# A Mamba block on one core: dBu products in sets of two and of four states over six PSUM banks, with one bank for y and one for the stages

## The edit

The six banks that are not y's and not the stages' become one group of four banks and one of two. The 16 states of a pass come in sets of 2, 4, 2, 4, 2 and 2: sets in the two banks and sets in the four banks by turns. A set of four states uses four row tiles of 32 time rows, each with its own bank; a set of two uses two tiles of 64 as before. The number of dBu matmuls and their size (128 columns each) stay. y has one bank, so the first sum of a pass waits for the gate of the pass before it. The stages have one bank, and some of them (the transposes of x, the dt products, some of z) borrow a bank of the two groups in a gap between sets. The positions of the stages, sums, gates and of the output projection move accordingly. The diagonals are stored and loaded per tile, in two DRAM buffers, one for each width.

```diff
@@ -40,11 +40,18 @@
 
 
 
-    LANES = 2
-    STATES = LANES
+    LANES = 4
     LR = P // LANES
-    SETS = N // STATES
-    SET_BUFS = 4 // STATES
+
+
+
+    WIDTH_OF = (2, 4, 2, 4, 2, 2)
+    FIRST = (0, 2, 6, 8, 12, 14)
+    IN_FOUR = (False, True, False, True, False, True)
+    SETS = len(WIDTH_OF)
+
+    FREED = (-2, 0, 2, 6, 8, 12)
+    KIND_NO = (0, 0, 1, 1, 2, 3)
     RS = SETS + 2
 
...
-        w_ada = diag[:].rearrange("p s k t n -> p (s k t n)")[:, 0:CC * EA * P].rearrange("p (c e) -> p c e", c=CC)
+        ident_half = sb("ident_half", [P, P // 2])
+        ident_quarter = sb("ident_quarter", [P, P // 4])
+        diag = sb("diag", [P, RS, T])
+
...
-        diag_dram = nc.dram_tensor("diag_dram", [LANES * LANE_AT], F32, kind="Internal").ap()
-
-        y_ps = [ctx.enter_context(nc.psum_tensor(f"y_ps{i}", [P, T], F32)) for i in range(2)]
-        dbu_ps = [ctx.enter_context(nc.psum_tensor(f"dbu_ps{i}", [P, STATES * T], F32)) for i in range(SET_BUFS)]
-        work_ps = [ctx.enter_context(nc.psum_tensor(f"work_ps{i}", [P, T], F32)) for i in range(2)]
+
+        ROW = {w: WIDTH_OF.count(w) * T for w in (2, 4)}
+        TILE_AT = {w: P // w * ROW[w] + P for w in (2, 4)}
+        diag_dram = {w: nc.dram_tensor(f"diag_dram{w}", [w * TILE_AT[w]], F32, kind="Internal").ap() for w in (2, 4)}
+
+        y_ps = ctx.enter_context(nc.psum_tensor("y_ps", [P, T], F32))
+        work_ps = ctx.enter_context(nc.psum_tensor("work_ps", [P, T], F32))
+        dbu_four = ctx.enter_context(nc.psum_tensor("dbu_four", [P, 4 * T], F32))
+        dbu_two = ctx.enter_context(nc.psum_tensor("dbu_two", [P, 2 * T], F32))
 
         loaded_c = sem("loaded_c")
         loaded_ada_w = [sem(f"loaded_ada_w{i}") for i in range(3)]
...
@@ -196,6 +206,20 @@
 
         def put_shared(pos, kind, j, b, lag, reader="act", pace=0.8):
             waiting.append((pos, len(waiting), kind, j, b, lag, reader, pace))
+
+
+        borrowed = {}
+
+        lent = {}
+
+        def put_borrowed(pos, kind, j, b, lag, bank, pace=0.8):
+
+            q, unit = int(pos // PASS), pos % PASS
+            s = 1 if bank < 4 else 2 if unit < 8 else 4
+            borrowed[kind, j, b] = (bank, q * PASS + (12 if s == 1 else 2 if s == 2 else 8))
+            lent.setdefault((q + 1 if s == 1 else q, s), []).append((kind, j, b))
+            put_stage(pos, kind, j, b, pace)
+            put(pos + lag, "act", kind, j, b)
 
...
             if first:
                 put(-86.6, "dve", "stats", 0, b)
@@ -272,50 +294,52 @@
                 put(front - 7, "pool", "rstd", 0, b)
                 put(front - 2.5, "act", "xh", 0, b)
             for i in range(DC):
-                put_shared(pair(i), "xt", i, b, 1.5)
+                put_borrowed(front + (8.1 if first else 2.1) + 0.6 * i, "xt", i, b, 1.5, 4 + i)
             if b + 1 < BATCHES:
-                put(pair(2), "sp", "load_x", b + 1)
+                put(front + (9.5 if first else 3.5), "sp", "load_x", b + 1)
+            for c in range(C):
+                put_shared(front + (9.9 if first else 4.6) + 4.4 * c, "in", c, b, 2.1, pace=0.9)
+            late = front + (35.1 if first else 30.1)
+            put_shared(late, "xp", 0, b, 4.4, pace=1)
+            put_shared(late + 6, "bct", 0, b, 1.2)
+            put(late + 7.4, "sp", "scatter", 0, b)
             for c in range(C):
                 if first:
-                    put_shared(pair(2 + 2 * c), "in", c, b, 3.5, pace=2)
+                    pos, bank = front + (44.1, 50.1)[c // 2], (2, 4)[c // 2] + c % 2
                 else:
-                    put_shared(front + 3.1 + 5.2 * c, "in", c, b, 3.1, pace=1.7)
-            late = front + (32.1 if first else 30.1)
-            put_shared(late, "xp", 0, b, 7.4, pace=2)
-            put_shared(late + 9, "bct", 0, b, 1.2)
-            put(late + 10.2, "sp", "scatter", 0, b)
-            for c in range(C):
-                put_shared(late + (8.4, 8.4, 13.2, 13.2)[c], "dt", c, b, 1.6 + c % 2)
-            soft = late + 17.5
+                    pos, bank = front + (40.1, 44.1)[c // 2], (4, 2)[c // 2] + c % 2
+                put_borrowed(pos, "dt", c, b, 1.6 + c % 2, bank)
+            soft = front + (53.2 if first else 47.6)
             put(soft, "act", "softplus_table")
             put(soft + 0.1, "act", "softplus", 0, b)
             put(soft + 0.2, "act", "exp_table")
             for c in range(C):
                 put(soft + 2 + 1.7 * c, "pool", "dtu", c, b)
                 put_shared(soft + 4 + 1.7 * c, "du", c, b, 1.2)
-            for k in range(KT):
-                put_shared(front + 46.2 + 4.6 * k, "z", k, b, 4, pace=2)
+            put_borrowed(front + 12.1, "z", 0, b, 2.6, 2, pace=1)
+            put_borrowed(front + 28.1, "z", 1, b, 2.6, 2, pace=1)
+            put_shared(front + (43.1 if first else 47.1), "z", 2, b, 2.6, pace=1)
+            put_borrowed(front + 60.1, "z", 3, b, 2.6, 2, pace=1)
             for s in range(SETS):
-                put(front + 48 + 0.1 * s if s < 2 else front + 50 + 2 * (s - 2) + 2, "sp", "diag", s, b)
+                put(front + (48, 48.1, 50, 52, 55, 57)[s], "sp", "diag", s, b)
 
         def silu_at(b):
-            return b * U + (15 if b == 0 else 26 if b + 1 < BATCHES else 12)
+            return b * U + (15 if b == 0 else 13 if b + 1 < BATCHES else 12)
 
         def silu(b):
             pos = silu_at(b) + 0.02
             put(pos, "act", "silu_table")
             put(pos + 0.1, "act", "silu_z", 0, b)
-            if b == 0:
-                put(pos + 0.2, "act", "exp_table")
-                pos = 28.8
+            put(pos + 0.2, "act", "exp_table")
+            if b + 1 < BATCHES:
+                pos = b * U + (31.5 if b == 0 else 26)
                 put(pos, "act", "silu_table")
-            if b + 1 < BATCHES:
                 put(pos + 0.3, "act", "silu_u", 0, b + 1)
-            put(pos + 0.4, "act", "exp_table")
+                put(pos + 0.4, "act", "exp_table")
 
         def epilogue(front, b):
             for i in range(DC):
-                put_shared(front + (9.6, 18.6)[i], "o", i, b, 8.2, "dve", pace=1.9)
+                put_shared(front + (25.5, 42.1)[i], "o", i, b, 4.8, "dve", pace=1.1)
 
         first_prologue()
         for b in range(BATCHES):
...
+                    put(2 * g + 2 + SUM_LAG + (1.3 if j == 0 else 0), "pe", "sum", b, c, j)
                     put(2 * g + 2, "pool" if g < G - 1 else "dve", "prod", b, c, j)
                     for n in range(2):
                         i = 2 * g + n
                         put(i, "dve", "scan", b, c, j, n)
                         put(i - RA + 1 if i >= RA else -70 + i, "act", "exp", b, c, j, n)
                 for s in range(SETS):
-                    no = q * SETS + s
-                    put(STATES * (no - SET_BUFS + 1) + 0.05 if no >= SET_BUFS else -3 + 0.1 * no, "pe", "dbu", b, c, s)
-                done = max((q + 1) * PASS + SUM_LAG + (2.9 if q < BATCHES * C - 1 else 1.4), silu_at(b) + 3)
+                    if q == 0 and s < 2:
+                        pos = -3 + 0.1 * s
+                    else:
+                        pos = q * PASS + FREED[s] + (2.85 if (q, s) in lent and s > 1 else 0.05)
+                    put(pos, "pe", "dbu", b, c, s)
+                done = max((q + 1) * PASS + SUM_LAG + (2 if q < BATCHES * C - 1 else 1.4), silu_at(b) + 3)
                 put(done, "dve", "gate", b, c)
-                if b < last or c < C - 2:
+                if q < BATCHES * C - 1:
...
+            put(UNITS + (-7.1 + 1.1 * c if c < C - 1 else SUM_LAG + 5), "pe", "o", 0, last, c)
+            put(UNITS + (-3.8 + 1.1 * c if c < C - 1 else SUM_LAG + 5.1), "pe", "o", 1, last, c)
         for i in range(DC):
             put(UNITS + 20 + i, "dve", "o", i, last)
             put(UNITS + 20 + i, "sp", "o", i, last)
-        free = [-80, -80]
...
-        own = {("xt", 0): work_ps[0][:], ("xt", 1): work_ps[1][:], ("in", 0): y_ps[0][:], ("in", 1): y_ps[1][:],
-               ("in", 2): spare[0], ("in", 3): spare[1], ("z", 0): spare[3], ("xp", 0): work_ps[0][:],
...
+
+        def sort_bc(eng, turned):
+            turned = turned.rearrange("p (k n) -> p k n", k=KT)
+            for rows, lo, hi, step in ((bc_rows[4][:], 2, 14, 6), (bc_rows[2][:, 0:2], 0, 12, 6), (bc_rows[2][:, 2:4], 12, 16, 2)):
+                op = eng(rows, turned[:, :, lo:hi].rearrange("p k (s n) -> p s k n", n=step)[:, :, :, 0:rows.shape[-1]])
+            op.then_inc(taken["bct"], 1)
 
         def stored_diag(s, r):
-            return bass.AP(diag_dram.tensor, r * LANE_AT + s * T, [[ROW, LR], [1, T]])
...
+                    pe.wait_ge(scan_done, borrowed[kind, j, b][1])
+                elif b == last and (kind, j) in (("o", 1), ("yt", C - 1)):
+                    pe.wait_ge(scan_done, UNITS - PASS + FREED[5])
                 was = previous[kind, j, b]
                 if first and was is not None:
                     if was == ("xp", 0, 0):
...
@@ -692,46 +733,51 @@
                     b, c = what[1:]
```

(112 more changed lines are left out.)

79 lines of the change are left out of this document (37 added, 42 removed).

## What the kernel has to compute

```python
# xn = layernorm(x) * (1 + scale) + shift;  x_in, z = xn @ in_proj_w.T;  u = silu(conv4(x_in))
# dt_r, B, C = split(u @ x_proj_w.T);  dt = softplus(dt_r @ dt_proj_w.T + dt_proj_b);  A = -exp(A_log)
def step(h, inp):                       # h: (batch, 512 channels, 16 states)
    dt_t, B_t, C_t, u_t = inp
    dA = jnp.exp(dt_t[:, :, None] * A)
    h = h * dA + (dt_t * u_t)[:, :, None] * B_t[:, None, :]
    y = jnp.einsum('bdn,bn->bd', h, C_t)
    return (h, y)
# y = (y + u * D_param) * silu(z);  out = x + gate * (y @ out_proj_w.T)
```

## The kernel as it stood

| | |
|---|---|
| time, median of 3 | 439.78 us (439.4 to 439.9) |
| the profiled execution's own time | 439.47 us |
| its span in the profile | 437.6 us |
| TensorE matmul busy | 417.5 us (95%) |
| TensorE weight load busy | 305.6 us (70%) |
| VectorE busy | 360.5 us (82%) |
| ScalarE busy | 297.4 us (68%) |
| GpSimd busy | 340.4 us (78%) |

### One profiled run, no edit

One profiled execution on the slowest core, in us unless ns is written; L12 is line 12 of the kernel. 1 busy time (PEld: TensorE's weight loads), 2 busy tenths in 40 slices (PEclk: granted clock), 3 DMA queues, 4 the chain that ended last, 5 costly groups with the idle time before them and its releaser, 6 DMA issues.

```text
span 437.6 us, 8976 instructions
## 1 busy us (share of the span) xinstructions
PE 417.5 (95%) x3604; PEld 305.6 (70%) x3604; DVE 360.5 (82%) x385; ACT 297.4 (68%) x425; POOL 340.4 (78%) x176
## 2 busy tenths in 40 slices
PE   8998799879999999999999999999999999999995
PEld 5545576657777767667777766667877777788774
DVE  3469778998786889898886889898877898899974
ACT  3459978596897654596888754487896677467520
POOL 2014976889799976789899986679889998799970
PEclk9999899999999999999999999999999999999999
DMA  7509610000266700020255700020245800010001
GB/s 265 203 3 334 244 49 0 1 2 5 17 208 196 211 1 18 9 73 3 9 172 185 220 0 1 25 72 1 8 117 197 264 3 25 25 49 2 1 0 49
DMA packets 29177, 35.80 MB, mean 82 GB/s; under 512 B 15184, under 2 KB 18000, under 8 KB 29136
## 3 DMA queue, kind: packets, MB, share of 16 engines
q1 hardware_dynamic: 29136, 35.23, 25.9%
HBM read 30.80 MB, written 4.42 MB: 80 GB/s over the span
## 4 chain that ended last, share of the span: by engine, by line
PE 82%; DVE 7%; ACT 5%; issue 4%; POOL 1%; DVEq 0%; POOLq 0%; ACTq 0%
PE dbu_ps L716 27%; PE y_ps L734 25%; PE work_ps L675 5%; PE work_ps L637 5%; DVE h L971 4%; PE work_ps L633 4%; PE work_ps L642 4%; DVE u L934 2%; PE work_ps L658 2%; PE work_ps L666 2%; PE work_ps L583 1%; PE work_ps L670 1%; POOL prod L554 1%; PE work_ps L626 1%; ACT d_a L872 1%
## 5 line engine op out<-in xcount | busy, mean ns | idle before, releaser
L554 POOL TENSOR_TENSOR prod<-h,c_rep 128x1024 f32<-128x1024 f32 x127 | 299.0, 2370 | 57.4 <-DVE h L971 55.6
L971 DVE TENSOR_TENSOR_SCAN h<-d_a,dbu_ps 128x512 f32<-128x512 f32 x256 | 296.6, 1205 | 48.0 <-PE dbu_ps L716 44.8
L872 ACT ACTIVATE d_a<-dt,a_neg 128x512 f32<-128x512 f32 x256 | 175.9, 718 | 59.1 <-DVE h L971 58.6
L716 PEld LDWEIGHTS dbu_ps<-diag,dtu_rows 64*128 64x128 f32 x2048 | 125.8, 188 | 58.6 <-issue 38.3
L716 PE MATMUL dbu_ps<-diag,dtu_rows 64*128 64x128 f32 x2048 | 149.0, 285 | 6.7 <-DVE h L971 5.6
L734 PE MATMUL y_ps<-ident,prod 128*128 128x128 f32 x1024 | 138.3, 279 | 0.0
L734 PEld LDWEIGHTS y_ps<-ident,prod 128*128 128x128 f32 x1024 | 112.7, 142 | 23.7 <-issue 12.1
L675 PE MATMUL work_ps<-yg_cols,w_out 128*128 128x512 f32 x64 | 33.0, 602 | 2.0 <-ACT yg_cols L854 2.0
L637 PE MATMUL work_ps<-w_z,xn 128*128 128x512 f32 x60 | 30.9, 605 | 0.7 <-ACT dt L840 0.7
L934 DVE SCALAR_TENSOR_TENSOR u<-work_ps,vec,u 128x511 f32<-128x511 f32 (+2 forms) x36 | 26.5, 737 | 5.9 <-ACT u L821 5.6
L633 PE MATMUL work_ps<-xn,w_x 128*128 128x512 f32 x48 | 25.5, 612 | 0.8 <-DVE u L934 0.8
(11 more groups left out here) (103 smaller groups left out, 264.1 us busy)
## 6 DMA issues: line engine op xcount, KB each, us to landing
c_rep<-c_dram SPq DMA_DIRECT2D x32, 512.0 KB, 4.7
diag<-diag_dram SPq DMA_DIRECT2D x48, 128.0 KB, 3.8
x_sb<-in_x_rows SPq DMA_DIRECT2D x4, 512.0 KB, 3.7
xt_sb<-in_x_cols SPq DMA_DIRECT2D x4, 512.0 KB, 3.4
diag_dram<-diag SPq DMA_DIRECT2D x16, 128.0 KB, 7.5
out_cols<-xt_sb SPq DMA_DIRECT2D x8, 256.0 KB, 2.0
diag<-in_ada_w SPq DMA_DIRECT2D x3, 512.0 KB, 6.9
w_x<-in_in_x_w SPq DMA_DIRECT2D x1, 512.0 KB, 7.3
```

The source lines that it names most:

```text
L554: nc.gpsimd.tensor_tensor(prod[:, g % RP].rearrange("p n t -> p (n t)"), h[:, g % RH].rearrange("p n t -> p (n t)"), c_rep[:, j, :], ALU.m ...
L716: op = nc.tensor.matmul(bank[:, k * P:(k + 1) * P], lhsT=rows[lane, k, :], rhs=diag[lane, (b * SETS + j) % RS, k].rearrange("p t n -> p (t ...
L872: nc.scalar.activation(d_a[:, i % RA, :], dt[:, q % RT, :], ACT.Exp, scale=a_neg[:, a_col:a_col + 1]).then_inc(da_ready, 1)
L971: nc.vector.tensor_tensor_scan(h[:, g % RH, n, :], d_a[:, i % RA, :], dbu, 0.0, ALU.mult, ALU.add).then_inc(scan_done, 1)
```

## On the chip

Slower: a run takes 1.6% more time than it did.

The changed kernel takes 446.94 us (445.93 to 447.01, 4 runs) beside 439.59 us for the kernel before on the same chip: a ratio of 1.0163, 95% interval 1.0149 to 1.0177, so 1.6% slower, 7.4 us. The profiled execution took 445.93 us. The prediction said 427 us with a range of 409 to 445 us.

What follows compares the result with a forecast made beforehand. It took TensorE to bound the loop, until GpSimd stops it some 50 us below today's time. 440 - 17 (cheaper products) + 5 (lost buffers) = 428 us, given as 427 us, range 409 to 445 us.

Steps and rivals of the forecast that it cites:

- A us less of TensorE is a us won, until GpSimd stops it.: In the loop, TensorE time removed is time won, until GpSimd at about 87% sets a floor some 50 us below today's time.
- Thirty-two weight loads need 1.6 to 1.95 us, so four tiles at a time save 17 us.: Four-state dBu sets: weight loads at 50 to 60 ns limit the saving to 0.4 to 0.7 us a set, 17 us taken.
- The lost buffers cost about 5 us.: One y bank: 16 passes wait some 0.3 us each, 5 us; shared stage bank: 0 to 3 us more, offset at the end.
- The end is offset by a shorter queue of sums.: At the end, a shorter queue of sums offsets the 0 to 3 us that shared stage banks cost in the steady part.
- The strongest way to the other side: a four-state set is late by one sum, 450 us.: Four-state products at 1.95 us fill the 2.4 us window; 0.7 us VectorE stalls plus gate waits outweigh the saving; slower 0.27.

## Afterwards

### Why the prediction was wrong

The main cause of the outcome: the second stage bank, the places and the second y bank that the change gives up cost more than the cheaper products are worth. Put into the kernel before by itself, the change's way of placing the stages with one bank shared made it 23.9 us slower (462.7 us), and with one y bank too 26.7 us (465.6 us). Of that the places alone are 7.5 us (446.8 us with the two stage banks kept), the shared stage bank 16.3 us, the y bank 2.9 us. The groups of four and two banks with their lending, in a kernel whose four-state sets run two tiles at a time and take 1.72 us for the 2.32 us of two sets of two, gave 16.5 us back, and four tiles at a time (1.17 us) another 2.8 us: 7.5 + 16.3 + 2.9 - 16.5 - 2.8 = 7.4 us, the loss measured. Each step is priced in this order only, and to 1 to 2.5 us. The gain of 19.3 us came for 37 us less product work, about half a us for each.

Step by step:

- "A us less of TensorE is a us won, until GpSimd stops it." This step failed. With the sets' banks as they were and half of the products of 60 sets left out, 27 us of product work less, the kernel before took 423.9 us for 439.4 us: 0.57 us of time for each us of product work. In the changed kernel, 17.6 us more of product work cost 2.8 us, 0.16 us for each. A busy share of 95%, or 98% in the loop, was read as the bound, but VectorE and GpSimd were at their own limit in parts of the kernel. In the loop, from 142.0 to 154.6 us, GpSimd was busy for 12.61 of 12.69 us, and from 183.4 to 194.5 us VectorE for 10.93 of 11.02 us. Here are two stretches of eight scans each in the last batch of the kernel before (length, then PE, PEld, DVE, ACT and POOL busy, clock, DMA share, GB/s), the same scans with half of the products of 60 sets left out, and two of the kernel after:

```profile
387.18:396.66 9.48, 9.48 (x107) 8.24 (x105) 9.48 (x10) 6.25 (x9) 9.48 (x5) 1.00 0.01 2
396.66:405.56 8.90, 8.90 (x102) 7.78 (x100) 8.90 (x9) 6.30 (x10) 8.90 (x5) 1.00 0.01 3
```

```profile
372.17:381.64 9.47, 8.91 (x94) 7.36 (x93) 9.47 (x10) 6.26 (x9) 9.47 (x5) 1.00 0.01 2
381.64:390.55 8.91, 7.66 (x82) 6.44 (x78) 8.91 (x10) 6.33 (x10) 8.91 (x5) 1.00 0.00 1
```

```profile
391.35:400.84 9.49, 7.49 (x115) 6.50 (x114) 9.49 (x10) 5.80 (x8) 9.31 (x4) 1.00 0.06 22
400.84:412.30 11.46, 11.46 (x97) 8.36 (x96) 9.76 (x10) 6.68 (x10) 9.32 (x4) 1.00 0.02 8
```

  TensorE, VectorE and GpSimd are all three busy without a break in the first two. With less TensorE work and nothing else changed, the same scans take 9.47 and 8.91 us, as before. In the first row of the kernel after, TensorE has 7.49 us of work, and the stretch still takes 9.49 us, the time of its scans. In the second row, with an output product in it, TensorE is busy throughout and VectorE idles 1.7 us. The page of the Trainium skill "Perfetto Trace Analysis", section "Identifying the Most-Contended Engine", says that TensorE's matmul busy share is not a good measure of how close one is to roofline (the engine's peak rate), and names MFU (the share of that peak that the matmuls use) and weight-load busy share instead. The weight loads were busy 70% here, beside 82% for VectorE and 78% for GpSimd, and the worth of 0.57 us for each us agrees that the 95% said too much.

- "Thirty-two weight loads need 1.6 to 1.95 us, so four tiles at a time save 17 us." The doubt behind this step was wrong: the loads set no limit. 32 loads and matmuls took 1.17 us, so 32 sets lost 1.15 us each, 37 us of product work. Loads seen 50 to 60 ns apart (the trace of the kernel before gives 44 ns for ten and 61 ns for sixteen) stood beside matmuls of two tiles and came no faster than these needed them: in the four-state set 32 of them fit in 0.98 us, 31 ns each. That the forecast gain of 17 us is near the measured 19.3 us is luck: half of the work saved, taken at twice its worth.

- "The lost buffers cost about 5 us." This was the large miss. The y bank was sized about right (2.9 us measured, 5 us taken). The stages that share one bank were taken at 0 to 3 us, set off by the end and so at nothing in the sum, with no row behind it, and cost 23.9 us: 16.3 for the one bank and 7.5 for the places, which the sum did not have at all. TensorE's work runs in the order of the program, so a stage whose bank still waits for the last convolution tap on VectorE holds up the dBu sets and sums behind it: from the kernel before to the changed one its waits on stages rose from some 8 us to some 37 us, its time without work from 20 to 53 us. The Trainium skill says on the page "Perfetto Trace Analysis", section "Matmuls", that independent groups of matmuls should rotate through PSUM banks, so that one is read while the next is made; the run with one shared bank agrees, at 16.3 us.

- "The end is offset by a shorter queue of sums." The other way: from the start of the last scan to the end it took 13.5 us for 10.8 us. Three products of about 1 us stand between the last sums, since their lent bank comes free only after the twelfth scan of the last pass, and leaving them out gave 2.4 us.

- "The strongest way to the other side: a four-state set is late by one sum, 450 us." The size and the side came near, the mechanism did not. VectorE waited for dBu 36 us, less than the 45 us before. Its longest wait, 8.55 us in the first pass, was for a lent bank behind ScalarE's softplus; copying that bank out earlier made the kernel 2.6 us faster.

The half clock is not the price of the banks and places: with the change's places and two banks the granted clock never fell and the kernel was 7.5 us slower, and with one bank its mean was 0.993 and the kernel was 23.9 us slower. In the changed kernel it fell to half (1.2 GHz) four times, each time during or behind waits of TensorE of 0.8 to 3.1 us, for 23.9 us in all (3.4 us before), and TensorE was busy in 19.9 us of them. So up to 10 us of its busy time there are the low clock's, an estimate; how much of the 7.4 us that makes, no run separates.

Left open besides: the price of each kind of lending inside the 16.5 us, and why the steps of an output product, spread over two stretches of eight scans in the last batch, do not fill the 2.0 us that TensorE idles in a stretch without one.

### What to carry to other kernels

Before giving up a buffer to make the busiest engine cheaper, price that engine's time: leave out part of its work and see what the kernel takes. Here 27 us less gave 15 us, and 37 us less could at that rate have given 21. A bank that the in-order engine shares with slow readers is priced by the work behind it in the queue, not by its own use; here it cost 16 us, most of what the cheaper products were worth.

When two kernels differ in three things at once, put each into the old kernel by itself. The loss of 7.4 us here was 26.7 us of price and 19.3 us of gain.

### What the runs showed of the hardware that was not expected

- Four row tiles of 32 run together as cleanly as two of 64: 32 float32 matmuls of 128 columns in 1.17 us beside 16 in 1.16 us.
- The order counts. The same 32 matmuls, with two tiles for all time blocks and then the other two, took 1.72 us, less than the 2.3 us of two tiles strictly in pairs. By the starts of its matmuls, those of the other two tiles begin 0.56 us into the set, while the first two tiles' go on starting until 0.88 us.
- Half of a set's matmuls take more than half of its time: 8 took 0.71 us and 16 took 1.16 us. Within a set the pairs start 0.11 us apart, but the second pair starts 0.21 us behind the first.
